# Attention scores from stacks of three fp32r products instead of six bf16 ones, two heads at a time on the two row halves of TensorE

## The edit

The stack of a head has three products of 16 rows (48 rows) in fp32r: q and k are each split into two parts, high and rest, and the stacks hold high x high, high x rest and rest x high. Even heads lie in partitions 0 to 47 (to 49 with the two rows of the maximum), odd heads in 64 to 111 (to 113). `scores_max` and `scores_exp` work on a pair of heads: the matmuls of the even and the odd head alternate, each into its own bank, and a pair fills both banks of the ring. It begins when both banks are free, and in both rings the reader of either bank waits for both. A bank of 2 x 256 columns now holds heads of the same parity. The bf16 covers for the causal mask (`hide`) stay as they were, one for a bank. The second split on ScalarE (`qk_mid`) and one of two subtractions on GpSimd (`qk_rest`) go.

In the same change: the tables have five rows (first, second, middle, next to last and last sequence) with new orders; the first sequence loads and normalizes x in two halves, its front alternates between the banks `wf` and `wk[1]`, VectorE does the rotation and the low part of its two key tiles, and the weights of the feed-forward part load behind x; the last sequence computes its tail in the ring `smax` and keeps its residual in `xt`, with norm and output in two halves. In `vaug` a head takes 20 columns instead of 32 (a matmul still reads 32).

The core of the diff, without the tables of steps and the renamed calls:

```diff
@@ -29,8 +29,11 @@
 
 
 
-PRODUCTS = 6
+PAIRS = UNITS // 2
+HALF = 64
+PRODUCTS = 3
 STACK = DK * PRODUCTS
+VSTEP = DK + 4
 MAXROWS = 2
 EPS = 1e-5
 DEQ = float(np.float32(1.0 / 127.0))
...
+def row(batch):
+
+    return (0, 1, 2, 2, 2, 2, 3, 4)[batch]
+
...
+def half(h):
+
+    return slice(HALF * (h % 2), HALF * (h % 2) + STACK), h // 2
+
+
+def half_rows(h):
+
+    return slice(HALF * (h % 2), HALF * (h % 2) + STACK + MAXROWS), h // 2
 
...
 
-        qs = sb("q_stack", [P, H, S], BF16)
-        ks = sb("k_stack", [P, H, S], BF16)
+        qs = sb("q_stack", [P, H // 2, S], F32)
+        ks = sb("k_stack", [P, H // 2, S], F32)
         prob = sb("prob", [P, UNITS, S], F32)
...
         sil = sb("sil", [P, SIL_SLOTS, S], F32)
         h_hi, h_lo = sb("h_hi", [P, FT, S], F32R), sb("h_lo", [P, FT, S], F32R)
         oT = sb("oT", [P, S], F32)
...
+        def front(b, d, n):
+
+            return wk[:, 1, :] if is_first(b, d) and n % 2 else wf[:, :]
+
+        def tail(b, d, n):
+
+            return smax[:, n, :] if is_last(b, d) else wk[:, n, :]
+
+        def resid(b, d):
+
+            return xt if is_last(b, d) else res
+
...
             def load_x(b, d):
                 wait_for(sp, E["x1T_full"], KT, b, d - 1, KT)
-                sp.dma_start(xt[:, :, :], xv[b + d]).then_inc(E["x_in"], 16)
+                if is_first(b, d):
+                    sp.dma_start(xt[:, 0:2, :], xv[b + d, :, 0:2, :]).then_inc(E["x_half"], 16)
+                    sp.dma_start(xt[:, 2:4, :], xv[b + d, :, 2:4, :]).then_inc(E["x_in"], 16)
+                else:
+                    sp.dma_start(xt[:, :, :], xv[b + d]).then_inc(E["x_in"], 16)
...
             def store_parts(b, d, t):
 
 
 
-                wait_for(sp, E["qk_low"], 4, b, d, t + 1)
+                wait_qk(sp, "low", b, d, t)
 
                 for g in (2 * (t // 2), 2 * (t // 2) + 1):
-                    wait_for(sp, E[f"stack_in{g}"], 2 * 16, b, d, 0)
-                high, two = (0, 0) if t % 2 == 0 else (2, 1)
-                for at, n, size in ((0, 0, 3), (3, high, 1), (4, two, 2)):
+                    wait_for(sp, E[f"stack_in{g}"], 4 * 16, b, d, 0)
+                for at, n, size in ((0, high_slot(t), 1), (1, 0, 2)):
                     sp.dma_start(scr[t, :, :, at:at + size, :].rearrange("h d n s -> (h d) n s"),
-                                 part[:, t % 2, n:n + size, :]).then_inc(E[f"parts_sent{t % 2}"], 16)
+                                 part[:, t % 2, n:n + size, :].bitcast(F32)).then_inc(E[f"parts_sent{t % 2}"], 16)
 
             def load(b, d, g):
 
+                if is_first(b, d):
+                    sp.wait_ge(E["ones_low"], 1)
+                    sp.wait_ge(E["ones_high"], 1)
                 for t in (0, 1):
-                    wait_for(sp, E[f"parts_sent{t}"], 96, b, d, 48 * (g // 2 + 1))
+                    wait_for(sp, E[f"parts_sent{t}"], 64, b, d, 32 * (g // 2 + 1))
                 wait_for(sp, E["t_full"], T_USES, b, d - 1, UNITS * (g + 1))
-                heads = slice(G * (g % 2), G * (g % 2 + 1))
                 for t, dst in ((2 * (g // 2), qs), (2 * (g // 2) + 1, ks)):
-                    sp.dma_start(dst[0:STACK, G * g:G * (g + 1), :], scr[t, heads].rearrange("h d n s -> (d n) h s"))\
-                        .then_inc(E[f"stack_in{g}"], 16)
+                    for odd in (0, 1):
+                        heads = slice(G * (g % 2) + odd, G * (g % 2 + 1), 2)
+                        sp.dma_start(dst[HALF * odd:HALF * odd + STACK, 2 * g:2 * g + 2, :],
+                                     scr[t, heads].rearrange("h d n s -> (d n) h s"))\
+                            .then_inc(E[f"stack_in{g}"], 16)
 
             def turn(b):
                 for q in range(SLOTS):
...
             def exps(b, shift, g, u):
                 k = UNITS * g + u
-                wait_for(act, E["t_full"], T_USES, b, shift, k + 1)
+                wait_for(act, E["t_full"], T_USES, b, shift, k - k % 2 + 2)
                 if u == 0:
                     wait_for(act, E["pv_full"], NG, b, shift, g)
-                act.activation(prob[:, u, :], sexp[:, k % EXP_BANKS, :], ACT.Exp, scale=DK ** -0.5)\
+                act.activation(prob[:, u, :], sexp[:, k % EXP_BANKS, :], FN.Exp, scale=DK ** -0.5)\
...
+                        act.activation(part[:, t % 2, high_slot(t), :], rope[:, t % 2, 0, :], FN.Copy)\
                             .then_inc(E["qk_hi"], 1)
-                    for d, t in due(ACT_AT["qk_mid"], q, b, ACT_START["qk_mid"]):
-                        wait_for(act, E["qk_rest"], 4, b, d, t + 1)
-                        act.activation(part[:, t % 2, 1, :], rope[:, t % 2, 0, :], ACT.Copy)\
-                            .then_inc(E["qk_mid"], 1)
...
             def row_max(b, d, g, u):
-                use, r, v = max_use(g, u), u // 5, u % 5
+                use, p, odd = max_use(g, u), u // 2, u % 2
                 bank = smax[:, use % MAX_BANKS, :]
-                wait_for(dve, E["s_full"], S_USES, b, d, use + 1)
-                if v == 4:
-                    last = dve.tensor_reduce(nm[:, g, 1, 2 * r:2 * r + 2],
+
+                wait_for(dve, E["s_full"], S_USES, b, d, use - odd + 2)
+                if p == 4:
+                    last = dve.tensor_reduce(nm[:, g, 1, odd:G:2],
                                              bank.rearrange("p (h c) -> p h c", h=2), AX.X, ALU.max)
                 else:
-                    h = 2 * r + v // 2
-                    if v % 2 == 0:
+                    h = 2 * (p // 2) + odd
+                    if p % 2 == 0:
                         last = dve.tensor_reduce(nm[:, g, 3, h:h + 1], bank, AX.X, ALU.max)
                     else:
...
-            def scores_max(b, d, g, u):
-                use, r, v = max_use(g, u), u // 5, u % 5
-                bank = smax[:, use % MAX_BANKS, :]
-                if u == 0:
-                    wait_for(pe, E[f"stack_in{g}"], 2 * 16, b, d + 1, 0)
-                ring_free(pe, E["s_out"], S_USES, MAX_BANKS, b, d, use)
-                head = G * g + 2 * r + v // 2
-
-                def score(h, i, at):
-                    return pe.matmul(bank[:, at:at + P * (i + 1)], qs[0:STACK, h, P * i:P * (i + 1)],
-                                     ks[0:STACK, h, 0:P * (i + 1)], start=False, stop=True,
-                                     skip_group_check=True)
-
-                if v == 4:
-                    diag = bank.rearrange("p (k c) -> p k c", c=P)[:, 1:4:2, :]
-                    pe.matmul(diag, identb[:, :], hide[:, :, :], start=True, stop=False, skip_group_check=True)
-                    score(G * g + 2 * r, 1, 0)
-                    last = score(G * g + 2 * r + 1, 1, 2 * P)
-                elif v % 2 == 0:
-                    pe.matmul(bank[:, 3 * P:S], identb[:, :], hide[:, 0, :], start=True, stop=False,
-                              skip_group_check=True)
-                    last = score(head, 3, 0)
-                else:
-                    pe.matmul(bank[:, 2 * P:S], identb[:, :], hide[:, :, :].rearrange("p k c -> p (k c)"),
-                              start=True, stop=False, skip_group_check=True)
-                    score(head, 2, 0)
-                    last = score(head, 0, 3 * P)
-                last.then_inc(E["s_full"], 1)
+            def widths(g, p, odd):
+
+                if p == 4:
+                    return (G * g + odd, 1, 0), (G * g + 2 + odd, 1, 2 * P)
+                head = G * g + 2 * (p // 2) + odd
+                return ((head, 3, 0),) if p % 2 == 0 else ((head, 2, 0), (head, 0, 3 * P))
+
+            def scores_max(b, d, g, p):
+                use = max_use(g, 2 * p)
+                banks = [smax[:, (use + odd) % MAX_BANKS, :] for odd in (0, 1)]
+                if p == 0:
+                    wait_for(pe, E[f"stack_in{g}"], 4 * 16, b, d + 1, 0)
+
+                for odd in (0, 1):
+                    ring_free(pe, E["s_out"], S_USES, MAX_BANKS, b, d, use + odd)
+                    if p == 4:
+                        at, cover = banks[odd].rearrange("p (k c) -> p k c", c=P)[:, 1:4:2, :], hide[:, :, :]
+                    elif p % 2 == 0:
+                        at, cover = banks[odd][:, 3 * P:S], hide[:, 0, :]
+                    else:
+                        at, cover = banks[odd][:, 2 * P:S], hide[:, :, :].rearrange("p k c -> p (k c)")
+                    pe.matmul(at, identb[:, :], cover, start=True, stop=False, skip_group_check=True)
+
+                both = list(zip(widths(g, p, 0), widths(g, p, 1)))
+                for n, two in enumerate(both):
+                    for bank, (h, i, at) in zip(banks, two):
+                        rows, c = half(h)
+                        last = pe.matmul(bank[:, at:at + P * (i + 1)],
+                                         qs[rows, c, P * i:P * (i + 1)].bitcast(F32R),
+                                         ks[rows, c, 0:P * (i + 1)].bitcast(F32R), start=False, stop=True,
+                                         skip_group_check=True)
```

(126 more changed lines are left out.)

435 lines of the change are left out of this document (242 added, 193 removed), and 39 rows, old and new, of tables (exp, max).

## The program it belongs to

```python
x = x + attn(layernorm(x), Wq, Wk, Wv, Wo)
x = x + ffn(layernorm(x), w_gate, w_up, w_down)

def attn(x, Wq, Wk, Wv, Wo):
    q, k = rope(heads(x @ Wq.T)), rope(heads(x @ Wk.T))
    v = heads(x @ Wv.T)
    scores = where(causal, q @ k.T / sqrt(16), -inf)      # per head, 512 x 512
    return (softmax(scores) @ v).merge_heads() @ Wo.T

def ffn(x, wg, wu, wd):                                   # int32 weights times 1/127
    return (silu(x @ wg.T) * (x @ wu.T)) @ wd.T
```

## The kernel as it stood

| | before |
|---|---|
| time, median | 652.01 us |
| time of the profiled execution | 649.24 us |
| its span in the profile | 647.5 us |
| TensorE (PE) busy | 567.9 us, 88% |
| VectorE (DVE) busy | 434.0 us, 67% |
| ScalarE (ACT) busy | 369.0 us, 57% |
| GpSimd (POOL) busy | 346.7 us, 54% |
| share of the chain that ended last | PE 65%, ACT 16%, DVE 8%, POOL 4%, waiting for nothing shown 3% |
| DMA | 54,827 packets, 67.89 MB |

### Its profile

How to read it: one execution, slowest core, us unless ns; L and a number is a source line. 1 busy time by engine, 2 the same in 40 slices (tenths; PEclk the granted TensorE clock), 3 DMA queues, 4 the chain that set the end, 5 groups by cost and what they waited for, 6 DMA issues and landing times.

```text
span 647.5 us, 11607 instructions
## 1 busy us (share of the span) xinstructions
PE 567.9 (88%) x4162; PEld 381.6 (59%) x4162; DVE 434.0 (67%) x1007; ACT 369.0 (57%) x661; POOL 346.7 (54%) x476
## 2 busy tenths in 40 slices
PE   0546886999999999999999999999999999897494
PEld 0332543476767666667657765776676666564364
DVE  3678587778577866788578857885778566741321
ACT  3321445557765766756765784587557656656241
POOL 4473277439842894379525972488328843153021
PEclk9965888999999999999999999999999999999879
DMA  7146126324541543335242444235414442202001
GB/s 275 32 146 195 49 83 196 104 72 138 137 141 36 160 118 127 88 110 168 99 115 83 154 138 118 74 108 148 131 46 136 100 154 60 50 2 66 0 1 34
DMA packets 54827, 67.89 MB, mean 105 GB/s; under 512 B 3312, under 2 KB 45552, under 8 KB 54768
## 3 DMA queue, kind: packets, MB, share of 16 engines
q1 hardware_dynamic: 52608, 63.19, 32.6%
q10 hardware_dynamic: 2160, 3.93, 1.6%
HBM read 37.49 MB, written 29.36 MB: 103 GB/s over the span
## 4 chain that ended last, share of the span: by engine, by line
PE 65%; ACT 16%; DVE 8%; POOL 4%; issue 3%; DMA 2%; SPq 1%; POOLq 0%; DVEq 0%
PE work L649 23%; PE sexp L724 9%; PE pvo L748 9%; PE front L649 8%; PE smax L680 7%; ACT prob L418 7%; ACT x2n L402 2%; ACT xt L402 2%; PE pvo L668 2%; PE smax L705 1%; PE work L662 1%; DVE row_max L524 1%; PE smax L694 1%; PE front L662 1%; ACT part L468 1%
## 5 line engine op out<-in xcount | busy, mean ns | idle before, releaser
L325 POOL TENSOR_SCALAR_AFFINE_SELECT prob<-prob 128x256 f32<-128x256 f32 x256 | 102.8, 408 | 186.9 <-ACT prob L418 181.0
L418 ACT ACTIVATE prob<-sexp 128x512 f32<-128x512 f32 x320 | 178.6, 599 | 33.2 <-PE sexp L724 30.5
L524 DVE TENSOR_REDUCE row_max<-smax 128x1 f32<-128x512 f32 x128 | 87.9, 687 | 78.2 <-PE smax L680 78.0
L724 PE MATMUL sexp<-q_stack,k_stack 98*128 98x512 bf16 (+3 forms) x512 | 117.6, 304 | 10.7 <-ACT prob L418 5.6
L680 PE MATMUL smax<-k_stack,q_stack 96*128 96x512 bf16 (+3 forms) x512 | 122.1, 310 | 0.0
L526 DVE TENSOR_REDUCE row_max<-smax 128x1 f32<-128x384 f32 x128 | 70.5, 551 | 20.9 <-PE smax L680 20.8
L748 PE MATMUL pvo<-prob,vaug 128*32 128x512 f32 (+3 forms) x1024 | 76.8, 440 | 1.5 <-ACT prob L418 1.3
L363 POOL TENSOR_TENSOR h_lo<-sil,h_hi 128x512 fp32r<-128x512 f32 x48 | 61.4, 1285 | 30.6 <-ACT h_hi L429 30.2
L724 PEld LDWEIGHTS sexp<-q_stack,k_stack 98*128 98x128 bf16 x512 | 41.1, 97 | 54.5 <-ACT prob L418 30.8
L680 PEld LDWEIGHTS smax<-k_stack,q_stack 96*128 96x128 bf16 x512 | 51.7, 101 | 13.0 <-issue 0.7
L748 PEld LDWEIGHTS pvo<-prob,vaug 128*32 128x32 f32 x1024 | 31.2, 110 | 47.2 <-issue 40.2
(11 more groups left out here) (108 smaller groups left out, 1257.0 us busy)
## 6 DMA issues: line engine op xcount, KB each, us to landing
parts<-part SPq DMA_DIRECT2D x32, 384.0 KB, 2.4
q_stack<-parts SPq DMA_DIRECT2D x32, 384.0 KB, 4.9
k_stack<-parts SPq DMA_DIRECT2D x32, 384.0 KB, 5.6
parts<-part SPq DMA_DIRECT2D x32, 256.0 KB, 2.5
xt<-x SPq DMA_DIRECT2D x8, 512.0 KB, 4.1
parts<-part SPq DMA_DIRECT2D x32, 128.0 KB, 2.4
res<-x SPq DMA_DIRECT2D x8, 512.0 KB, 3.9
out<-res SPq DMA_DIRECT2D x8, 512.0 KB, 3.3
```

The costliest lines, as they stand in the source:

```text
L325: pool.affine_select(out=v, in_=v, compare_op=ALU.is_ge, fill=0.0, base=0, pattern=[[0, 2], [1, P]], channel_multiplier=-1).then_inc(E["ma ...
L418: act.activation(prob[:, u, :], sexp[:, k % EXP_BANKS, :], ACT.Exp, scale=DK ** -0.5)\
L524: last = dve.tensor_reduce(nm[:, g, 3, h:h + 1], bank, AX.X, ALU.max)
L724: return pe.matmul(bank[:, at:at + S - P * j], ks[0:rows, h, P * j:P * (j + 1)], qs[0:rows, h, P * j:S], start=True, stop=True)
```

## Measured

The edit cost 22.4% of the run time.

The kernel after the change took 797.95 us (median of two, 796.57 and 799.32) against 652.01 us before: 1.2243 times the time, 95% interval [1.2205, 1.2281].

What follows compares the result with a forecast made beforehand. The prediction took TensorE as the limit of the steady stretch (busy 69.05 of 70 us at full clock) and summed 652 - 53 (overlapping halves) - 12 (front and tail) + 15 (rings) = 602 us, with a range of 572 to 634 us.

Steps and rivals of the forecast that it cites:

- TensorE sets the steady time: Steady stretch: TensorE is the limit, busy 69.05 of 70 us at full clock, with VectorE next at 52.68.
- I count three quarters, 53 us: Score matmuls: overlapping row halves save up to 70 us of 141 us of issue; three quarters, 53 us, is counted.
- the pace of fp32r on full rows: Score matmuls: 512 columns hold TensorE 0.22 us, bf16 or fp32r alike, so the change of type costs nothing.
- narrow matmuls held by their weight loads: Score pairs: with the shared issue of a pair, the reason to count 53 us of the possible 70 us.
- the proof from the value matmuls: Column quarters: 32 pvo matmuls start within 2.1 us, against 4.4 us one after another; taken as evidence that halves may overlap.
- I give back 15 us: Rings: a pair needs both banks free and its reader waits for both, so TensorE and reader alternate; 15 us lost.
- VectorE's share of a turn, 75 to 83%: Rings: with reader and TensorE alternating, VectorE goes from 75% to about 83% in a shorter turn.
- 12 us from the start and tail: First sequence's front and the tail: rearranged, some 12 us less; TensorE was busy 24.61 of 60 us in the front.
- the halves do not overlap, and the emptied rings add their waits: Scores and rings: the 70 us never appear, new front only offsets waits, about 655 us; within 2% had chance 0.07.

## Review

### Why the prediction was wrong

The prediction was 602 us in a range of 572 to 634; the kernel took 798 us.

**The main cause.** Before, TensorE was full (69.05 of 70 us) at full clock. The change took no matmul time away, and it broke this state in two ways, each of which is enough. Pairs that fill and empty a ring of two banks as one make TensorE and the reader take turns: pairs alone, on the old bf16 stacks and tables, took the kernel from 653.5 to 815.7 us, with 103 us more idle time of TensorE (59 to 162 us), some 50 us for the lower clock and 8 us more work. Matmuls of 48 rows in fp32r between matmuls of full rows hold TensorE twice as long (0.43 us for 512 columns, 0.22 us before): these stacks alone, with each bank on its own, took 803.1 us, with work at full clock up from 550 to 629 us, some 90 us for the lower clock and 20 us less idle time. In the change as a whole the two offset each other in part: 4 to 7 us more work at full clock, 65 us more idle time and, by the estimate from the clock's records, some 80 us because the granted clock was at its lower level for 241 us instead of 63. To undo one of the two brings little or a part back: the kernel after without the pairs' locks took 801.7 us, and with bf16 in the same stacks 749.7 us.

**Right in part: TensorE sets the steady time.** It remained first in the chain, with 59%, and the busy shares of all other engines fell. But it now waited for readers: busy 63.30 of 70 us in the steady stretch.

**Wrong: "I count three quarters, 53 us" for halves that overlap.** The step took the pace of fp32r on full rows (0.22 us for 512 columns) for the half rows and priced no way in or out. What it held back for, narrow matmuls held by their weight loads, was not the loss: 128 columns before held 0.055 us with weight loads recorded at 0.097. The halves did overlap (a pair of 384 columns in bf16 behind full rows and ahead of another pair held 0.173 us, where one of 384 before held 0.165), but a pair of 512 columns in fp32r alone between full rows held 0.43 us, what two heads had cost. Per head of eight score matmuls at full clock the holds were 1.20 us before and 1.07 after, 17 us less over 128 heads; the covers ahead of them rose from 0.23 to 0.41 us a head, 23 us more. So scores and covers are some 6 us more and not 53 less. Row changes cost 0.10 us each way, and fp32r another 0.11 us once, for the first matmul or pair on half rows behind full rows or a gap. The Trainium skill, "TensorEngine Tiling (Array Packing)", Key Properties, says that changing the tiling mode drains TensorE; the trace agrees: a cover of 128 columns held for 0.06 us before full rows and for 0.16 us before half rows.

**Right about overlap, silent on its price: the proof from the value matmuls.** The step read 32 records of value matmuls (the tile pvo, on column quarters) in 2.1 us as 10,240 columns moved twice as fast as one after another. The overlap was there, and larger than that. These are fp32 matmuls, two records for each of the 512 in the program, and an fp32 record is dearer than a bf16 one: in the kernel before, transposes in fp32 on the whole array, one after another, hold 0.109 us for 128 columns where bf16 holds 0.055:

```profile
340.21 1.04 PE L662 MATMUL work<-ident,attn 128*128 128x128 f32 x8
341.08 0.39 PE L724 MATMUL sexp<-q_stack,k_stack 98*128 98x384 bf16 x2
```

The value matmuls start in fours, one on each quarter, within 0.02 us, and the next four start 0.109 us later for 128 columns and 0.43 us later for 512 (medians): four cost what one fp32 record costs, if products and transposes cost alike, which was not run apart. What the 32 did not offer was the price of a change, since they stand in one run; only the last of them hints at it, with a hold of 0.205 us ahead of full rows where the last of the four before it held 0.089.

**Wrong, and the largest: "I give back 15 us" for the ring.** The alternation was foreseen and mis-sized by some ten times: pairs alone cost 162 us. It was reckoned from VectorE's share of a turn, 75 to 83%. But the price of a ring that is emptied whole is not paid by the busiest engine's share; it is paid wherever a pair comes to a bank that is still being read, by a TensorE that works in program order, while reads of 0.6 to 0.7 us go on. With pairs alone such waits for the readers came 126 times, 90.6 us in all, against 41 times and 12.5 us without pairs.

**Missed: the clock.** The prediction had no term for it and so let it stay at full. It fell behind stretches made of scores, covers and value products: in the kernel after with TensorE busy for 3.87 of 5 us ahead of such a fall, but in the kernel with the new stacks alone also with TensorE recorded busy for 3.43 of 3.5 us or more, 11 times out of 11 in mid-run. The Trainium skill, "TensorE: Matmul & The Clock Gate", Part 1, says that the throttled clock is the default and activity releases it. The falls behind gaps agree; those 11 agree only if recorded busy time is not that activity, and what the chip counts is not settled here. So why the clock fell stays open; that it did, and for how long, is on record, and its price of some 80 us is an estimate from that.

**Not shown: 12 us from the start and tail.** TensorE was busy for 25.15 us of the first 60 instead of 24.61 and waited 14.3 us for the first x instead of 15.3. New tables, start and tail together are worth 31 us, but against a kernel with the same stacks and pairs on the old tables (829.2 us); they were not taken apart.

**The other side.** The strongest rival was "the halves do not overlap, and the emptied rings add their waits", at 655 us. Its first half did not come true, its second half was part of the mechanism, and its price lacked the size of the waits, the ways in and out of half rows, and the clock.

### What to carry to other kernels

A ring of two banks that is filled and released as one is no ring: where TensorE works in program order and the reader needs longer than the filling, keep each bank's own wait, or try four banks before you pair (not run here). Packing two small matmuls on row halves wants runs of them: here each change between half and full rows cost 0.10 us each way and fp32r another 0.11 us on the way in, so a pair of 512 columns alone between matmuls of full rows gained 0.12 us of 0.44 in bf16 and nothing in fp32r, while directly behind other half rows a pair of 384 held 0.18 us in fp32r where two heads one after another took 0.33. A kernel with longer runs was not tried. In a kernel whose TensorE is full at full clock, give the clock a term of its own: it cost some 80 us here, and some 90 us with the new stacks alone, where the gaps had become fewer.

### What the hardware showed that was not expected

- Between half rows and full rows TensorE lost about 0.10 us in each direction: a cover of 128 columns held 0.16 us instead of 0.06, a bf16 matmul of 512 columns 0.32 instead of 0.22, and 0.22 again where the next matmul was on half rows too.
- Fp32r on half rows cost 0.11 us more than bf16 once, on the way in, and hardly more after that: a pair of 384 columns behind full rows and ahead of half rows held 0.280 against 0.173 us, but 0.18 us directly behind a pair of 512 on half rows; a pair of 512 alone between full rows held 0.43 against 0.32 us, directly behind half rows 0.32 against 0.31. On full rows 512 columns hold 0.22 us in both types. The weight load of a stack on half rows is recorded with 186 ns in fp32r and 95 ns in bf16 (medians), and in the pairs it starts together with its matmul; that a weight load that nothing covers is the 0.11 us would fit and was not tested.
- Four fp32 value matmuls on the four column quarters started within 0.02 us and held TensorE for 0.109 us at 128 columns, as long as one fp32 transpose of 128 columns on the whole array.
- The granted clock fell to its lower level with TensorE recorded busy almost without a gap (3.43 of 3.5 us or more, 11 times), when what it did was short matmuls on half rows and covers; the scores in bf16 on full rows of the kernel before kept the full clock from 130 to 550 us.
